# A neural operator's norm: spread before gather, regrouped activations and turns, a w transform in two parts

**Trace summary.** One profiled execution on the slowest core, in us unless ns is written; L12 is line 12 of the kernel. 1 busy time (PEld: TensorE's weight loads), 2 busy tenths in 40 slices (PEclk: granted clock), 3 DMA queues, 4 the chain that ended last, 5 costly groups with the idle time before them and its releaser, 6 DMA issues. The chain is left out here.

```text
span 7388.8 us, 158145 instructions
## 1 busy us (share of the span) xinstructions
PE 5595.6 (76%) x64982; PEld 3434.1 (46%) x65090; DVE 3428.5 (46%) x5288; ACT 3395.5 (46%) x5695; POOL 252.2 (3%) x36
## 2 busy tenths in 40 slices
PE   4777777876877777777768748999997556995775
PEld 2553543544534535535526513333332446994453
DVE  5445454454455445444454461000002675554888
ACT  2445445344444453453353346666665324442342
POOL 0000000000000000000000000000000000000000
PEclk8788888887887887888788779999998676775887
DMA  2011101101101111101101110000000000000000
GB/s 87 35 42 53 53 24 53 53 24 53 53 25 53 53 50 53 50 27 53 50 27 53 50 31 1 2 1 1 2 1 1 0 0 3 5 5 14 0 0 13
DMA packets 31513, 212.99 MB, mean 29 GB/s; under 512 B 20144, under 2 KB 24624, under 8 KB 25520
## 3 DMA queue, kind: packets, MB, share of 16 engines
q1 hardware_dynamic: 30960, 204.37, 7.1%
HBM read 198.69 MB, written 6.93 MB: 28 GB/s over the span
## 5 line engine op out<-in xcount | busy, mean ns | idle before, releaser
L1090 ACT ACTIVATE E<-att_ps 128x512 f32<-128x512 f32 x1278 | 751.4, 593 | 377.9 <-PE att_ps L1041 377.7
L1041 PE MATMUL att_ps<-queries,XP 64*64 64x512 f32 x5112 | 732.4, 599 | 35.9 <-issue 33.5
L1053 PE MATMUL att_ps<-E,X 64*64 64x512 f32 x5112 | 728.3, 607 | 15.5 <-ACT E L1090 10.7
L383 PE MATMUL PS<-RS,tab 64*128 64x256 f32 x2560 | 447.5, 476 | 362.3 <-DVE RS L605 362.3
L598 DVE TENSOR_TENSOR Z<-Z,PS 128x1024 f32<-128x1024 f32 x320 | 389.6, 1217 | 532.0 <-PE PS L383 532.0
L535 ACT ACTIVATE Z<-PS,vecs_now 128x1024 f32<-128x1024 f32 x320 | 355.6, 1111 | 501.1 <-PE PS L479 401.6
L383 PEld LDWEIGHTS PS<-RS,tab 64*128 64x128 f32 x2560 | 276.5, 223 | 548.6 <-issue 506.9
L475 PE MATMUL PS<-Z,conv_now 128*128 128x512 f32 x1024 | 504.6, 615 | 0.0
L300 ACT COPY Y<-PS 128x288 f32<-128x288 f32 x64 | 41.9, 655 | 977.0 <-PE PS L439 977.0
L439 PE MATMUL PS<-MB,WS 64*64 64x8 f32 x18432 | 421.9, 229 | 67.1 <-issue 65.4
L439 PEld LDWEIGHTS PS<-MB,WS 64*64 64x64 f32 x18432 | 410.6, 184 | 83.7 <-issue 82.6
(11 more groups left out here) (256 smaller groups left out, 10523.3 us busy)
## 6 DMA issues: line engine op xcount, KB each, us to landing
WS<-in_spec SPq DMA_DIRECT2D x32, 4608.0 KB, 14.7
ZW<-in_pix SPq DMA_DIRECT2D x9, 4096.0 KB, 13.4
HML<-in_weights SPq DMA_DIRECT2D x1, 2760.0 KB, 9.5
result<-H SPq DMA_DIRECT2D x1, 2240.0 KB, 12.0
hid<-in_txt SPq DMA_DIRECT2D x4, 308.0 KB, 3.9
att<-mha_of SPq DMA_DIRECT2D x64, 17.8 KB
att<-mha_of SPq DMA_DIRECT2D x64, 17.5 KB
hid<-TT SPq DMA_DIRECT2D x64, 16.0 KB
```

The lines of the kernel that those rows point to most:

```text
L383: mm = pe.matmul(PS[:, 6 + e, CASE * half:CASE * half + CASE], t(f"spread{half}")[rows, :], roots[rows, p % 2, 3, :], start=True, stop=True)
L1041: mm = pe.matmul(ps[H2 * side:H2 * side + H2, j % 4, :], XF[r:r + H2, at:at + H2], Q[r:r + H2, half, :], start=True, stop=True)
L1053: mm = pe.matmul(ps[to:to + H2, 4 + 2 * half + r, :], X[rows, j, :], E[rows, j % 4, :], start=(p == 0), stop=(j >= NJ - 2))
L1090: act.activation(E[:, j % 4, :], ps[:, j % 4, :], ACT.Exp, accum_out=SUM[:, j, bass.ds(n, 1)]).then_inc(weighed, 1)
```

**Timings so far.**

| what | value |
|---|---|
| median of 3 runs | 7399.25 us (7398.06 to 7402.18) |
| the profiled execution's own time | 7390.58 us |
| span of that execution in the trace | 7388.8 us |
| TensorE busy (matmul / weight load) | 5595.6 us (76%) / 3434.1 us (46%) |
| VectorE / ScalarE busy | 3428.5 us (46%) / 3395.5 us (46%) |
| one layer, between the starts of its norm and the next one's, in the octet looked at | about 105 us |
| granted TensorE clock, mean | 0.83 |

**Computes.**

```python
B, H, W = (64, 64, 64)              # images, height, width
WIDTH, LAYERS, M1, M2 = (32, 4, 12, 12)
h = layer_norm(x @ fc0_w + fc0_b, ln0_g, ln0_b)
h = jnp.transpose(h, (0, 3, 1, 2))
for i in range(LAYERS):
    w1 = w1r[i] + 1j * w1i[i]
    w2 = w2r[i] + 1j * w2i[i]
    x1 = spectral_conv(h, w1, w2)   # rfft2, 2 x 12 x 12 modes mixed, irfft2
    x2 = jnp.einsum('bchw,oc->bohw', h, conv_w[i]) + conv_b[i][None, :, None, None]
    h = x1 + x2
    h = jnp.transpose(h, (0, 2, 3, 1))
    h = layer_norm(h, ln_g[i], ln_b[i])
    if i < LAYERS - 1:
        h = gelu(h)
    h = jnp.transpose(h, (0, 3, 1, 2))
h = gelu(h @ fc1_w + fc1_b)         # and fc2, fc3
```

**Patch.** In a norm's step TensorE issues the spread of pair s-2 ahead of the gather of pair s-1. Activations of pairs 0 and 1 stay in step 6 behind the rough root, those of 2 and 3 go to step 7, ahead of its rough root. The turns of pairs 0 and 1 stand in step 7 between the multiply and the root, that of pair 2 is the first in step 8, that of pair 3 the last; pairs 4 to 7 stay at the end. The w transform is done in two passes: blocks j 0 to 2 for all groups once six turns are done, then block 3 for all groups once eight are done.

```diff
@@ -234,8 +234,8 @@
         CASE = CHUNK // 2
 
 
-        FINISH_AT = {6: range(0, 4), NP + 1: range(4, NP)}
-        TURN_AT = {7: range(0, 3), 8: range(3, 4), NP + 2: range(4, NP)}
+        FINISH_EARLY, FINISH_LATE = {7: (2, 3)}, {6: (0, 1), NP + 1: range(4, NP)}
+        TURN_FIRST, TURN_MID, TURN_LAST = {8: (2,)}, {7: (0, 1)}, {8: (3,), NP + 2: range(4, NP)}
         Z = sb("Z", [P, TILES, PIX])
         ZW = sb("ZW", [P, TILES, PIX])
         WS = sb("WS", [P, MODES * MODES, 2 * CH])
@@ -358,17 +358,6 @@
                         if s >= 2:
                             pe.wait_ge(y_kept, n * NP + s - 1)
                         make(s).then_inc(y_made, 1)
-                    if 1 <= s <= NP:
-                        p = s - 1
-                        if p < 2 and case_free is not None:
-                            case_free(4 + p)
-                        if p >= 2:
-                            pe.wait_ge(rooted, n * NP + p - 1)
-                        pe.wait_ge(squared, n * NP + p + 1)
-                        for j in range(4):
-                            frm = SQ[:, 2 * (p % 2) + j // 2, CASE * (j % 2):CASE * (j % 2) + CASE]
-                            mm = pe.matmul(PS[32 * j:32 * j + 32, 4 + p % 2, 0:CASE], t("gather"), frm, start=True, stop=True)
-                        mm.then_inc(var_made, 1)
                     if s >= 2:
                         p = s - 2
                         if p == 0 and case_free is not None:
@@ -382,6 +371,17 @@
                                 rows = slice(64 * e, 64 * e + 64)
                                 mm = pe.matmul(PS[:, 6 + e, CASE * half:CASE * half + CASE], t(f"spread{half}")[rows, :], roots[rows, p % 2, 3, :], start=True, stop=True)
                         mm.then_inc(spread_made, 1)
+                    if 1 <= s <= NP:
+                        p = s - 1
+                        if p < 2 and case_free is not None:
+                            case_free(4 + p)
+                        if p >= 2:
+                            pe.wait_ge(rooted, n * NP + p - 1)
+                        pe.wait_ge(squared, n * NP + p + 1)
+                        for j in range(4):
+                            frm = SQ[:, 2 * (p % 2) + j // 2, CASE * (j % 2):CASE * (j % 2) + CASE]
+                            mm = pe.matmul(PS[32 * j:32 * j + 32, 4 + p % 2, 0:CASE], t("gather"), frm, start=True, stop=True)
+                        mm.then_inc(var_made, 1)
 
             def first(octet):
                 def make(p):
@@ -394,8 +394,8 @@
             def layer_step(it, n):
 
 
-                def along_w(group, v):
-                    for j in range(2 * TILES):
+                def along_w(group, v, js):
+                    for j in js:
                         g, hh = j // 2, j % 2
                         for img in range(TILE_IMG):
                             rows, to = slice(CH * img, CH * img + CH), slice(CH * j, CH * j + CH)
@@ -404,11 +404,12 @@
                             if v == 1 and j == 2 * TILES - 1:
                                 mm.then_inc(u_mm, 1)
 
-                pe.wait_ge(turned, (it + 1) * NP)
-                pe.sem_inc(passed, 1)
-                for group in range(GROUPS):
-                    for v in range(2):
-                        along_w(group, v)
+                for js in (range(0, 3), range(3, 4)):
+                    pe.wait_ge(turned, it * NP + 2 * js[-1] + 2)
+                    pe.sem_inc(passed, 1)
+                    for group in range(GROUPS):
+                        for v in range(2):
+                            along_w(group, v, js)
 
                 for half in range(2):
                     for img in range(TILE_IMG):
@@ -527,6 +528,11 @@
         def _(act):
             def norm(n, func):
 
+                def finish(pairs):
+                    for p in pairs if func is not None else ():
+                        act.wait_ge(norm_done, n * NP + p + 1)
+                        act.activation(part(Z, p), part(Z, p), func, bias=vecs[:, 2:3], scale=vecs[:, 1:2]).then_inc(z_done, 1)
+
                 act.wait_ge(vecs_ready, n + 1)
                 for s in range(NP + 2):
                     if s < NP:
@@ -535,16 +541,14 @@
                         act.activation(rows_by_two(Z, s), two, ACT.Identity, bias=vecs[:, 0:1]).then_inc(y_kept, 1)
                         act.wait_ge(y_kept, n * NP + s + 1)
                         act.activation(SQ[:, 2 * (s % 2):2 * (s % 2) + 2, :].rearrange("p a n -> p (a n)"), part(Z, s), ACT.Square, bias=epsb[:, 1:2]).then_inc(squared, 1)
+                    finish(FINISH_EARLY.get(s, ()))
                     if 1 <= s <= NP:
                         p = s - 1
                         act.wait_ge(var_made, n * NP + p + 1)
                         if p >= 2:
                             act.wait_ge(rooted, n * NP + p - 1)
                         act.activation(roots[:, p % 2, 0, :], PS[:, 4 + p % 2, 0:CASE], ACT.Abs_reciprocal_sqrt, bias=epsb[:, 0:1]).then_inc(rough, 1)
-                    if func is not None:
-                        for p in FINISH_AT.get(s, ()):
-                            act.wait_ge(norm_done, n * NP + p + 1)
-                            act.activation(part(Z, p), part(Z, p), func, bias=vecs[:, 2:3], scale=vecs[:, 1:2]).then_inc(z_done, 1)
+                    finish(FINISH_LATE.get(s, ()))
 
             def layer_step(it, n, func):
                 for part in range(2):
@@ -590,12 +594,19 @@
         def _(dve):
             def norm(n, it=None):
 
+                def turn(pairs):
+                    for k in pairs if it is not None else ():
+                        dve.wait_ge(z_done, it * NP + k + 1)
+                        dve.transpose(part(ZW, k), part(Z, k)).then_inc(turned, 1)
+
                 for s in range(1, NP + 3):
                     p = s - 1
+                    turn(TURN_FIRST.get(s, ()))
                     mine, var = roots[:, p % 2, :, :], PS[:, 4 + p % 2, 0:CASE]
                     if 0 <= s - 2 < NP:
                         dve.wait_ge(spread_made, n * NP + s - 1)
                         dve.tensor_tensor(part(Z, s - 2), part(Z, s - 2), PS[:, 6:8, :].rearrange("p a n -> p (a n)"), ALU.mult).then_inc(norm_done, 1)
+                    turn(TURN_MID.get(s, ()))
                     if p < NP:
                         dve.wait_ge(rough, n * NP + p + 1)
                         dve.scalar_tensor_tensor(out=mine[:, 1, :], in0=var, scalar=LN_EPS, in1=mine[:, 0, :], op0=ALU.add, op1=ALU.mult).then_inc(half_root, 1)
@@ -603,10 +614,7 @@
                         dve.tensor_tensor(mine[:, 2, :], mine[:, 1, :], mine[:, 0, :], ALU.mult).then_inc(bettered, 1)
                         dve.wait_ge(bettered, n * NP + p + 1)
                         dve.scalar_tensor_tensor(out=mine[:, 3, :], in0=mine[:, 2, :], scalar=3.0, in1=mine[:, 0, :], op0=ALU.subtract, op1=ALU.mult).then_inc(rooted, 1)
-                    if it is not None:
-                        for k in TURN_AT.get(s, ()):
-                            dve.wait_ge(z_done, it * NP + k + 1)
-                            dve.transpose(part(ZW, k), part(Z, k)).then_inc(turned, 1)
+                    turn(TURN_LAST.get(s, ()))
 
             def split_pixels(octet, c):
 
```

**Estimate beforehand.** TensorE was taken to set the pace in the layer norms, so the reorder acts only at a norm's two ends. 0.6 + 0.9 = 1.5 us per layer, 48 over 32 layers, gave 7447 us, range 7392 to 7505.

**After the run.** Change in run time: +0.67%.

The changed kernel took 7449.14 us (median of 4 runs, 7445.74 to 7453.1), against 7399.73 us before: a ratio of 1.0067, 95% interval 1.0049 to 1.0084. Its profiled execution has a span of 7444.0 us, 55.2 more than before. The last operation of the operator's `mlp` begins at 4412.8 us in place of 4357.8, so all but 0.2 us was lost in the operator; the token stages behind it took the same.

What follows compares the result with a forecast made beforehand.

Steps and rivals of the forecast that it cites:

- a norm's start loses about 0.6 us: Layer norm start: the second gather (0.64 us) moves behind the wait for first roots, carrying about 0.6 us to the tail.
- the order makes no difference in the steady stretch: Layer norm's steady stretch: TensorE never waits; a pair's products, gather and spread follow each other whatever their order, no gain.
- the w transform in two passes brings the first bank 0.9 us later per layer: Behind the turns: eight rounds stay eight, the last group queues behind; first finished bank 0.9 us later in each layer.
- the estimates for these three (7.2, 2.6 and 3.7 us): W transform: first bank 7.2 us after its start, that start 2.6 us earlier; before the change, bank after 3.7 us.
- earlier turns: Layer norm tail: split activations and two turns moved into VectorE's idle time gain only 0.3 us up to the last turn.
- The first norms: The first norms may lose a little as well; no size given, left to the range.
- The strongest way to the other side: W transform's last quarter partly beside the rest; 2 us back per norm less 0.6: about 7355 us; over 0.2% faster: 0.16.
- both of its terms: Per layer, 0.6 us lost at the norm's start and 0.9 us by the later first bank of the w transform.

**Why the time came out where the prediction put it, and why its reasons were half wrong.**

**The main cause.** The kernel got slower by 0.67% because TensorE, with the spread issued ahead of the gather, waits 2.08 us in place of 1.51 for the first roots of every layer norm, and then runs at a granted clock of 0.67 in place of 1.00 for some 5 us. With the gather put back first in the second step alone the kernel took 7372.77 us, 76 less than the 7449.08 of a changed kernel with the w transform whole that ran beside it. That the clock, and not the order, makes most of it was shown by filling the wait with four useless matmuls in the changed order: 7396.23 us, about 53 less than the changed kernel's 7449.14 (47 by the ratios to the kernel before). From the first spread to the fifth products the granted clock has a mean of 0.78 in all 32 layer norms of the changed kernel's trace; in the traces of the kernel before and of both these others it is 1.00 in all 32. The first spread takes over 1.3 us in 26 of the changed kernel's 32 (in the others more of the slow stretch lies behind it), and 1.14 us or less in all 32 of each of the other three.

**The step that a norm's start loses about 0.6 us.** The place and the direction were right, the size was not. From its first products to its eighth a layer norm takes 32.73 us in the changed kernel and 30.57 with the gather first in the second step, so the start costs 2.16 us. With the wait filled it takes 31.04: the gather's own delay is 31.04 - 30.57 = 0.47 us; the other 32.73 - 31.04 = 1.69 us are the slower clock, 54 us over 32 norms. The step that failed is the one that counted only the gather's 0.64 us as moved behind the wait: that the clock falls behind a wait 0.57 us longer was not in the sum.

**The step that the order makes no difference in the steady stretch.** Wrong, and in the change's favour: from one pair's products to the next it takes 4.44 to 4.50 us where it was 4.64. That wins back 31.25 (before) - 30.57 = 0.68 us of the start's 2.16 in each layer norm, so that the net loss is 1.48 us, 47 us over 32. The shapes in the rows suggest why: the inverse w transform and the spread both work on 64 rows by 128 columns, the gather on 128 by 32, the products on 128 by 128. With the spread next to the inverse w transform there are three changes of shape in a period, not four. The Trainium skill, "TensorEngine Tiling (Array Packing)", Key Properties, says that "Changing tiling mode (not just tile) drains the TensorE"; the 0.2 us agree with that, but no run separates the drain from other effects of the order.

**The step that the w transform in two passes brings the first bank 0.9 us later per layer.** The picture was right: with three of four column groups the rounds did not get fewer. In the trace the transform's matmuls start in eight rounds of 16 before (5.88 us); after, in eight rounds of 12 and then eight of 4 (8.56 us). (The forecast read about sixteen matmuls side by side out of 128 in 5.88 us at 0.869 us each; these numbers make 18.9, but sixteen is what the starts show.) But the term was mis-sized. Over the layers behind another layer's norm the first bank came 6.75 us after a start 2.72 us earlier, against 3.94 before (means), so 0.1 us later where 0.9 was forecast: the estimates for these three (7.2, 2.6 and 3.7 us) missed by 0.1 to 0.45, all the same way. A higher clock may be part of it, which no run separates: on the mean of all layers it was granted 0.79 in the transform in two passes, 0.66 in the whole one before. At the h transform the whole span was even 0.23 us shorter than before, with 0.47 us of earlier turns in it (0.3 was forecast). With the w transform whole again the changed kernel took 7449.08 us, against 7449.14 with the two passes: this term, 29 of the predicted 48 us, measured zero, give or take some 18 us by an estimate from the intervals of the two ratios (1.007 and 1.0067).

**The first norms,** which the prediction left to its range, lost 2.4 us in each of 8 octets, 19 us. They came back only with the gather first in every step (69.69 us from the first products to the h transform, against 71.85 in the changed kernel and 69.42 before). The filled wait, which was filled in the layer norms alone, left them at 71.61, and the clock did not fall further there: from the first products to the w transform its mean is 0.69 in the changed kernel and 0.66 before. The trace points to the order itself. In a first norm TensorE waits for roots at nearly every step, and the gather, from which the next roots are made, now stands behind that wait: in the octet looked at, between spreads that both take 2.08 us, one starts 5.16 us behind the other (1726.20 and 1731.36), where it was 4.73 (1705.78 and 1710.51).

So the predicted 7447 us and the measured 7449.14 agree by luck: errors cancelled. Of the 54 us that the traces show by stretches (the medians are 49 apart, the forecast was 48), the layer norms hold 28 more than forecast (47 against 19), the first norms 19 that were left out, the last layers' ends 9; from the eighth products to the h transform there are 35 less (a gain of 6, where a loss of 29 was forecast) and behind it 15 less. The strongest way to the other side, a transform whose last quarter runs partly beside the rest, for 7355 us, did not happen: with the gather put back first in every step, so that only the activations, the turns and the split were left, the kernel took 7386.92 us against 7394.64 before.

What stays open is why the stretch from the h transform to the next norm is shorter by 0.2 to 0.5 us in all the changed kernels, and whether shape changes alone make the 0.2 us of a period.

**What to carry to other kernels.**

A reorder on TensorE is to be judged by the waits it lengthens, not only by the instructions it delays: here 0.57 us more of waiting cost 1.69 us by the slower clock, 32 times. Where a stage starts with a wait, leave the work that can fill it in front of it, and choose the better order only once the pipeline is full; that variant was 0.32% faster than the kernel before. A forecast that meets the time has not been confirmed by that: one run per term was needed to see that both of its terms were mis-sized.

**What the runs showed of the hardware.**

- The granted clock held at 1.00 over a wait of 1.51 us and dropped (mean 0.67 over the next 5.2 us) after one of 2.08 us, with nearly the same busy stretch ahead of both (11.7 us at 1.00).
- Eight 128-column instructions of no use (four matmuls), 1.16 us in all, ahead of that wait left 0.90 us of it; the clock stayed at 1.00 in all 32 norms and the kernel was some 50 us faster (7396.23 us against 7449.14).
- In the pipeline with the spread directly behind the inverse w transform (both 64 rows by 128 columns) the spread starts 0.11 us sooner after it than the gather did, and what follows the spread 0.09 us sooner: a period of 4.44 us in place of 4.64.
- Three column groups of 32x32 matmuls take as many rounds as four: run in two passes, the same 128 instructions took eight rounds of 12 and eight of 4, 8.56 us, in place of eight rounds of 16, 5.88 us.
